# A new static order of steps on all four compute engines of a two-layer attention and expert kernel, without idle products

## What was changed

All four orders are replaced. The three groups of idle products at the start and the one before the last layer (24, 4, 4 and 24 of them) are gone. On PE the own half's lin2 stands before set.ctx_turn1 and other.lin2 before own.hidden/0; expert products go in pairs; the combine transpose (late.comb1_turn) comes after the fifth gate and up plane and the down products go in groups. On POOL own.lin2 stands before the splits. Since set.ctx_rows1 now stands before other.ca on PE, it waits for the copies of the other half's probabilities, whose banks it writes. The arithmetic is the same; late.attn steps that do nothing on DVE are no longer listed. The orders of ACT and DVE are cut below: what is left out follows PE's new order from the middle of the first layer on.

```diff
--- before.py
+++ after.py
@@ -105,73 +105,72 @@
 
 
 PE_ORDER = """
-    set.idle/24/6 own.x_turn set.fold_w set.fold_bias own.fold set.context_kv set.idle/4/3 other.x_turn
-    set.query_keys other.fold own.n1_turn own.scores set.value_out other.n1_turn
-    set.ctx_turn other.scores set.idle/4/0 own.probs_turn own.ca other.probs_turn other.ca set.ctx_rows1 own.n2_turn own.lin1
-    set.ctx_turn1 own.lin2 other.n2_turn other.lin1 own.y_turn own.gate0 own.hidden/0 own.hidden/1 other.lin2 own.out/0
-    own.hidden/2 own.out/1 own.hidden/3 own.out/2 own.hidden/4 own.out/3 own.hidden/5 own.out/4 other.y_turn
-    own.hidden/6 own.out/5 other.gate0 own.hidden/7 own.out/6 other.hidden/0 own.out/7 other.hidden/1
-    other.out/0 other.hidden/2 other.out/1 other.hidden/3 other.out/2 own.lat_turn other.hidden/4
-    other.out/3 own.q_rows other.hidden/5 own.k_rows other.out/4 other.hidden/6 other.out/5 other.hidden/7
-    own.k_turn/0 own.k_turn/1 other.out/6 own.q_turn/0 own.q_turn/1 own.v_rows other.out/7 late.attn/0
-    late.attn/1 other.lat_turn late.attn/2 late.attn/3 other.k_rows late.attn/4 late.attn/5 other.v_rows
-    late.attn/6 other.k_turn/0 other.k_turn/1 late.attn/7 late.attn/8 late.attn/9 late.attn/10 late.attn/11
-    late.attn/12 late.attn/13 late.attn/14 late.attn/15 late.attn/16 late.attn/17 late.wo_first late.attn/18
-    late.wo set.idle/24/5 late.z_turn late.route late.gate_up/0 late.gate_up/1 late.gate_up/2 late.shared late.gate_up/3
-    late.gate_up/4 late.gate_up/5 late.gate_up/6
-    late.comb1_turn late.gate_up/7 late.weights/1 late.weights/2 late.down/1 late.weights/3
-    late.down/2 late.gate_up/8 late.weights/4 late.down/3 late.weights/5 late.down/4 late.gate_up/9 late.weights/6
-    late.down/5 late.weights/7 late.gate_up/10 late.down/6 late.weights/8 late.gate_up/11 late.down/7
-    late.weights/9 late.gate_up/12 late.down/8 late.weights/10 late.gate_up/13 late.down/9 late.weights/11
-    late.gate_up/14 late.down/10 late.weights/12 late.gate_up/15 late.down/11 late.weights/13 late.gate_up/16 late.down/12
-    late.weights/14 late.down/13 late.weights/15 late.down/14 late.weights/16 late.down/15 late.turn_back late.down/16
+    set.fold_w set.fold_bias own.x_turn own.fold set.context_kv set.query_keys own.n1_turn other.x_turn
+    set.value_out other.fold own.scores set.ctx_turn other.n1_turn other.scores own.probs_turn own.ca
+    other.probs_turn own.n2_turn set.ctx_rows1 other.ca own.lin1 own.lin2 other.n2_turn set.ctx_turn1
+    other.lin1 own.y_turn own.gate0 other.lin2 own.hidden/0 own.hidden/1 own.out/0 own.hidden/2 own.out/1
+    own.hidden/3 own.hidden/4 own.out/2 other.y_turn own.out/3 other.gate0 own.hidden/5 own.hidden/6
+    own.out/4 own.out/5 own.hidden/7 own.out/6 own.out/7 other.hidden/0 other.hidden/1 other.hidden/2
+    other.out/0 other.hidden/3 other.out/1 own.lat_turn other.hidden/4 other.hidden/5 other.out/2
+    other.out/3 own.q_rows own.k_rows other.hidden/6 other.hidden/7 other.out/4 other.out/5 own.k_turn/0
+    own.k_turn/1 own.q_turn/0 own.q_turn/1 own.v_rows other.out/6 other.out/7 late.attn/0 late.attn/1
+    late.attn/2 other.lat_turn late.attn/3 other.k_rows late.attn/4 late.attn/5 other.v_rows late.attn/6
+    other.k_turn/0 other.k_turn/1 late.attn/7 late.attn/8 late.attn/9 late.attn/10 late.attn/11 late.attn/12
+    late.attn/13 late.attn/14 late.attn/15 late.attn/16 late.attn/17 late.attn/18 late.wo_first late.wo
+    late.z_turn late.route late.gate_up/0 late.gate_up/1 late.gate_up/2 late.shared late.gate_up/3
+    late.gate_up/4 late.comb1_turn late.gate_up/5 late.gate_up/6 late.weights/1 late.weights/2
+    late.gate_up/7 late.weights/3 late.gate_up/8 late.weights/4 late.weights/5 late.gate_up/9 late.weights/6
+    late.gate_up/10 late.weights/7 late.down/1 late.down/2 late.down/3 late.down/4 late.down/5 late.down/6
+    late.weights/8 late.weights/9 late.gate_up/11 late.weights/10 late.gate_up/12 late.gate_up/13
+    late.weights/11 late.weights/12 late.gate_up/14 late.gate_up/15 late.weights/13 late.down/7 late.down/8
+    late.down/9 late.weights/14 late.weights/15 late.gate_up/16 late.down/10 late.down/11 late.down/12
+    late.down/13 late.down/14 late.weights/16 late.down/15 late.turn_back late.down/16
 """
 
 ACT_ORDER = """
-    own.x_turn other.x_turn set.query_keys own.n1_turn own.scores other.n1_turn set.ctx_turn
-    other.scores own.probs_turn set.split/1 other.probs_turn set.ctx_rows1 own.n2_turn set.ctx_scaled own.lin1 set.split/4
-    set.split/5 set.split/2 other.n2_turn set.split/0 other.lin1 set.split/6 own.y_turn own.hidden/0
-    own.hidden/1 own.hidden/2 own.hidden/3 own.hidden/4 own.hidden/5 set.split/7 other.y_turn own.hidden/6
-    own.hidden/7 set.split/8 other.hidden/0 other.hidden/1 other.hidden/2 set.split/3 other.hidden/3
...
+    own.x_turn set.query_keys set.split/1 other.x_turn own.n1_turn set.ctx_turn own.scores other.n1_turn
+    own.probs_turn other.scores other.probs_turn own.n2_turn set.ctx_rows1 own.lin1 set.ctx_scaled
+    set.split/4 other.n2_turn set.split/5 set.split/2 set.split/0 own.y_turn set.split/6 other.lin1
+    own.hidden/0 own.hidden/1 own.hidden/2 own.hidden/3 other.y_turn own.hidden/4 set.split/7 own.hidden/5
+    own.hidden/6 own.hidden/7 set.split/8 other.hidden/0 set.split/3 other.hidden/1 other.hidden/2
...
 """
 
 POOL_ORDER = """
-    own.x_stats own.fold other.x_stats set.context_kv set.ctx_stats other.fold own.n1_norm set.value_out
-    other.n1_norm own.ca other.ca set.ctx_unit set.ctx_scaled set.split/1 set.split/4 set.split/5
-    set.split/2 own.lin2 own.n3_norm set.b2_parts set.split/0 set.split/6 other.lin2 other.n3_norm
-    set.split/7 set.split/8 own.moe_back set.split/3 own.q_rows own.k_norm other.moe_back
-    other.k_norm set.split/9 late.attn/9 set.split/10 set.split/11 set.split/12 late.wo late.no_norm late.score_low late.gate_up/0
+    own.x_stats other.n1_norm own.n1_norm set.context_kv own.fold other.x_stats set.ctx_stats other.fold
+    own.ca set.ctx_unit other.ca set.ctx_scaled own.lin2 set.split/1 set.split/4 own.n3_norm set.value_out
+    set.split/5 set.split/2 set.split/0 other.lin2 other.n3_norm set.split/6 set.split/7 set.split/8
+    set.b2_parts own.moe_back set.split/3 own.q_rows own.k_norm other.moe_back late.attn/9 other.k_norm
+    set.split/9 set.split/10 set.split/11 set.split/12 late.wo late.no_norm late.gate_up/0 late.score_low
     late.gate_up/1 late.gate_up/2 late.gate_up/3 late.gate_up/4 late.gate_up/5 late.gate_up/6
 """
 
 DVE_ORDER = """
     own.x_stats own.x_norm set.fold_w set.fold_bias own.fold set.context_kv other.x_stats own.n1_norm
-    other.x_norm set.bias_halves set.context_v set.ctx_stats other.fold own.scores set.value_out other.n1_norm
-    set.ctx_norm own.probs set.consts other.scores own.ca other.probs own.n2_norm
-    other.ca set.ctx_unit set.ctx_rows1 set.ctx_halves own.lin1 other.n2_norm own.lin2 set.ctx_turn1 own.n3_norm set.b2_parts
-    own.y_norm other.lin1 set.shift own.y_turn own.gate0 other.lin2 own.out/0 own.out/1 other.n3_norm
-    own.out/2 own.out/3 other.y_norm own.out/4 other.y_turn own.out/5 other.gate0 own.out/6 own.out/7
-    own.moe_back other.out/0 other.out/1 own.lat_norm other.out/2 own.lat_turn other.out/3 own.q_rows
-    own.k_rows other.out/4 own.k_low/0 own.q_unit/0 other.out/5 own.q_unit/1 own.k_low/1 own.q_low/0
-    own.q_low/1 own.k_norm other.out/6 own.q_turn/0 own.q_turn/1 other.out/7 other.moe_back late.attn/0
...
+    other.x_norm set.context_v set.bias_halves set.ctx_stats other.fold set.ctx_norm own.scores
+    other.n1_norm set.value_out own.probs other.scores own.ca other.probs own.n2_norm set.ctx_unit
+    set.ctx_rows1 other.ca own.lin1 other.n2_norm own.lin2 set.consts set.ctx_halves own.n3_norm
+    set.ctx_turn1 own.y_norm other.lin1 set.b2_parts set.shift own.gate0 own.y_turn other.lin2 other.n3_norm
+    own.out/0 other.y_norm own.out/1 own.out/2 own.out/3 other.gate0 own.out/4 own.out/5 other.y_turn
+    own.out/6 own.out/7 own.moe_back own.lat_norm other.out/0 other.out/1 own.lat_turn other.out/2
+    other.out/3 set.split/9 own.q_rows own.k_rows own.k_low/0 own.q_unit/0 own.k_low/1 own.q_unit/1
+    own.q_low/0 other.out/4 own.q_low/1 own.k_norm other.out/5 own.q_turn/0 own.q_turn/1 other.out/6
...
 """
 
 
@@ -535,6 +534,7 @@
                     pe.wait_ge(ctx_feat, 1)
                     src = ctx_nT[:, :, :].rearrange("p j m -> p (j m)")
                     pe.wait_ge(qk_ready, 2)
+                    pe.wait_ge(attn0_act[OTHER], PT1_READY)
                     mm(bank(1, SA), src, W("Wk"), start=True, stop=True).then_inc(ctx1_psum, 1)
                     pe.wait_ge(vp_ready, 1)
                     mm(bank(1, SB_), src, W("Wv"), start=True, stop=True).then_inc(ctx1_psum, 1)
```

(44 more changed lines are left out.)

## The computation

```python
x = x + L0_xattn(layernorm(x), ctx)      # diagonal self-attention (= a linear map), cross-attention over 32
                                         # context rows with 8 heads, 128-512-128 ReLU layer, 3 layernorms
x = x + L0_ffn(layernorm(x))             # 8 experts 128-128-128, top 2 by score, ReLU
x = x + L1_xattn(ctx, layernorm(x), mask)  # queries from x, keys and values from ctx and all 512 rows of x,
                                         # 8 heads of 64, unit-length q and k, softmax, Wo, layernorm
x = x + L1_ffn(layernorm(x))             # 32 experts 128-64-128, 4 of 8 groups, top 6, SiLU gate, shared expert
```

## Baseline

| | |
|---|---|
| time, median of 3 runs | 163.87 us (162.57 to 163.98) |
| the profiled execution | 163.53 us, span 161.7 us on core 6 (cores 157.5 to 161.7) |
| granted clock by core | 0.863 (core 6) to 0.935 (core 3) |
| busy, core 6: PE / DVE / ACT / POOL | 129.4 / 86.3 / 71.8 / 60.2 us |
| idle products (L507) | 56 of 256 columns, 9.5 us of PE |
| PE clock, 40 slices of 4.04 us | 9965569959857656999998799999999985899999 |
| PE busy, 40 slices | 7765856398185779888694979999999949989993 |

### Profiler output for the unedited kernel

The page is one execution under the profiler, slowest core; times in us unless marked ns, Lnnn a source line. Parts: engine busy times, 40 slices in busy tenths (PEclk is TensorE's granted clock), DMA queues, the critical chain, the costliest instruction groups (busy, mean ns, idle before and its releaser), DMA issues.

```text
span 161.7 us, 2416 instructions; the slowest of 8 cores (157.5 to 161.7 us)
## 1 busy us (share of the span) xinstructions
PE 129.4 (80%) x845; PEld 102.6 (63%) x845; DVE 86.3 (53%) x284; ACT 71.8 (44%) x147; POOL 60.2 (37%) x83
## 2 busy tenths in 40 slices
PE   7765856398185779888694979999999949989993
PEld 5452634384084559777463857898998837757872
DVE  6363666524044790989679661812132548346762
ACT  3000213214235321366396848996774518632320
POOL 3112140105879590166463730198420114530000
PEclk9965569959857656999998799999999985899999
DMA  5996998000000000000000000000000000000001
GB/s 124 244 323 231 357 298 309 3 0 0 0 0 0 3 0 4 0 0 2 2 0 4 0 0 0 4 0 0 0 4 0 0 0 0 4 2 0 2 4 32
DMA packets 2239, 7.91 MB, mean 49 GB/s; under 512 B 561, under 2 KB 1249, under 8 KB 1842
## 3 DMA queue, kind: packets, MB, share of 16 engines
q1 hardware_dynamic: 1888, 7.64, 14.7%
q10 hardware_dynamic: 338, 0.10, 0.3%
HBM read 7.61 MB, written 0.13 MB: 48 GB/s over the span
## 4 chain that ended last, share of the span: by engine, by line
PE 51%; DVE 22%; POOL 10%; issue 6%; ACT 5%; DMA 3%; DVEq 0%; SPq 0%; POOLq 0%; ACTq 0%
PE PS L692 8%; PE PS L561 6%; PE PS L802 4%; PE PS L499 4%; PE PS L501 4%; PE PS L500 4%; DMA s_slab<-slab 3%; DVE s_X L1345 3%; DVE s_stat L1237 3%; POOL s_rstd L1058 3%; DVE s_nrm L1250 3%; PE PS L745 2%; PE PS L746 2%; PE PS L584 2%; PE PS L488 2%
## 5 line engine op out<-in xcount | busy, mean ns | idle before, releaser
L1058 POOL TENSOR_TENSOR s_rstd<-s_mv,s_mhalf 128x2 f32<-128x2 f32 x14 | 9.9, 707 | 43.3 <-DVE s_mv L1244 43.3
L953 ACT ACTIVATE s_pr<-PS,s_shift,s_rnk 128x256 f32<-128x256 f32 x32 | 16.2, 561 | 4.0 <-PE PS L746 4.0
L692 PEld LDWEIGHTS PS<-s_vt,s_pr 128*128 128x128 f32 x128 | 15.8, 192 | 1.0 <-issue 0.2
L692 PE MATMUL PS<-s_vt,s_pr 128*128 128x65 f32 x128 | 16.4, 271 | 0.0
L889 ACT ACTIVATE s_er<-PS,s_slab 128x256 f32<-128x256 f32 x16 | 7.5, 470 | 9.7 <-PE PS L501 9.7
L982 ACT ACTIVATE s_er<-PS 128x256 f32<-128x256 f32 x17 | 6.5, 384 | 11.4 <-PE PS L501 10.8
L1073 POOL TENSOR_TENSOR s_nnk<-s_ssk,s_mhalf 128x8 f32<-128x8 f32 x4 | 6.6, 1653 | 12.0 <-DVE s_ssk L1373 11.9
L1237 DVE BATCH_NORM_STATS2 s_stat<-PS 128x6 f32<-128x128 f32 x12 | 2.9, 284 | 14.9 <-PE PS L564 9.3
L499 PE MATMUL PS<-s_xh,s_gbuf 128*128 128x256 f16 x34 | 10.4, 306 | 0.0
L507 PE MATMUL PS<-s_still 128*128 128x256 f16 x56 | 9.5, 342 | 1.0 <-DVE s_still L1473 1.0
L500 PE MATMUL PS<-s_xl,s_gbuf 128*128 128x256 f16 x34 | 10.3, 303 | 0.0
(11 more groups left out here) (256 smaller groups left out, 340.0 us busy)
## 6 DMA issues: line engine op xcount, KB each, us to landing
s_gbuf<-slab SPq DMA_DIRECT2D x1, 2176.0 KB, 18.7
s_slab<-slab SPq DMA_DIRECT2D x1, 1360.0 KB, 21.9
s_slab<-slab SPq DMA_DIRECT2D x1, 1024.0 KB, 11.9
s_slab<-slab SPq DMA_DIRECT2D x1, 768.0 KB, 8.0
s_RW<-rows SPq DMA_DIRECT2D x1, 532.0 KB, 6.7
s_slab<-slab SPq DMA_DIRECT2D x1, 516.0 KB, 9.7
s_slab<-slab SPq DMA_DIRECT2D x1, 404.0 KB, 5.6
s_X<-x SPq DMA_DIRECT2D x2, 128.0 KB, 4.1
```

Source lines behind the costliest of these rows:

```text
L692: last = mm(PV[g][t][:, h % HG * DV:(h % HG + 1) * DV], both(pr[:, n % SLOTS, :], j)[:, tile(t)], vt[:, 2 * kp + j, h, :], start=False, st ...
L953: last = nc.scalar.activation(both(pr[:, k % SLOTS, :], j), both(SIM[SIM_BANK[k]], j), ACT.Exp, bias=shift[:, :], scale=rnk[:, hf, t, hd:h ...
L1058: g.tensor_tensor(rstd[:, s, :], mv[:, s, :, 1], mhalf[:, 0:NT], ALU.pow).then_inc(rstd_ready[s], 1)
```

## Timing with the edit

The kernel now needs 5.3% less time.

The kernel after takes 155.03 us (median of 4 runs, 154.28 to 157.94) against 163.92 us before: 8.9 us less, ratio 0.9468 with a 95% interval of 0.9383 to 0.9554.

What follows compares the result with a forecast made beforehand. PE was held up by its own order, with POOL's fifth split bounding the first expert product. Sum: 163.9 - 2 (first expert product) - 1.5 (expert stage) - 0.5 (combine transpose) + 1 (idle products) = 160.9 us, range 157.0 to 165.0.

Steps and rivals of the forecast that it cites:

- the term for the expert stage: The other half's second product, about 4.5 us, moves ahead of the experts into PE's idle time; perhaps 1.5 us survives.
- The terms at the first expert product: Split chain on POOL runs with fewer waits and ends near 57 us, so the first expert product gains 2 us.
- the 1 us for the idle products: Loss charged for removing PE's idle products: 0.5 us at the start and 0.5 us at the end.
- The stall of 3.93 us: PE idles before the own half's second product until context keys can be turned; removal takes 4 us or more off that half.
- The bound named: The first expert product needs the fifth split; POOL works on the splits from 43.58 to 58.94 us, before PE's 59.27.
- The earlier combine transpose: In the last layer, the combine transpose two planes earlier gives about 0.5 us.
- The way to slower: Without idle products the clock halves through most of 20 to 40 us: 3 us early, 3 late, ending at 166 us.
- The added wait: The extra wait costs nothing, since the next product waits for the same copy.

## Review

### Why the prediction had the direction right and the size too small

The prediction was 160.9 us, made of 2 us at the first expert product, 1.5 us in the expert stage, 0.5 us in the last layer, and 1 us lost by dropping the idle products. The measured time was 155.03 us against 163.92 us before.

**The step that failed** is the term for the expert stage: of a product of about 4.5 us that leaves it, 1.5 us were said to survive. The stage fell by 5.4 us (27.0 to 21.6 us). The terms at the first expert product (2 us, measured 2.6) and in the last layer (0.5 us, measured 1.1) were nearer, and the 1 us for the idle products did not show in the time.

**Main cause.** The new order of the first layer, on all engines together, makes the kernel faster. With the old order from the experts on, and with the idle products, that part alone took 154.4 to 157.7 us in four runs, and its trace runs level with that of the kernel after (key turn at 77.9 and 77.8 us, PE's end at 149.1 and 149.4 us). It works in two ways. A whole product, the other half's second linear layer, runs ahead of the experts instead of between them: the stage from the first expert product to the own key turn falls from 27.0 to 21.6 us. And short steps that the first layer waits for are no longer queued behind weight splits, so that this product fits in ahead without delaying the experts: their first product comes at 56.3 and not at 58.9 us. Together this is 8.0 us at the key turn (85.8 to 77.8 us, median of the cores). From there to the turn of z after loses 1.1 us, up to the first gate product another 0.3 us, and the last layer gives back 1.1 us, which is 7.7 us at the end of the median core.

**The stall of 3.93 us was real, and not what was paid for.** The prediction took as first cause that PE waits with the own half's second product until the context keys can be turned, and gave 2 us to its removal, since the fifth split bounds the first expert product. Undone alone in the kernel before, on all four engines, it moved that product from 45.8 to 41.2 us and the time not at all (ratio 1.003, interval 0.999 to 1.007). The bound named was the right one: the fifth split still ended at 58.1 us in the median of the cores, 0.34 us ahead of the first expert product, because POOL waited 2.06 us for the own half's variance before the first split. Two queues held the path back as well. A power of 0.7 us on POOL stood behind the fourth split, and DVE waited 4.92 us for it; and PE waited 4.47 us for features from ACT. The prediction read what POOL does between the first and the fifth split as one block that must be passed, and did not ask what else stands in POOL's queue behind the block. Page "PSUM — Partial Sum Buffer" of the Trainium skill, section "Engine vs sequencer instructions", says that the queues of ScalarE, VectorE and GpSimdE are strictly first in, first out; the trace with both second products early agrees, with the variance ready at 50.8 us and its power begun at 55.67, right behind the split.

**The 2 us came another way.** The prediction let POOL start the splits at about 45 us and end the fifth near 57 us. In the kernel after the first split starts at 42.8 us and the fifth ends at 55.1 us (medians of the cores). POOL can start so early because both things ahead of the splits come earlier: the normalisation of the context keys starts at 33.9 and not 38.3 us, and the own half's second product runs at 38.7 us, where the prediction had it near 41. The row of the kernel before:

```profile
...
38.76 1.64 POOL L1028 TENSOR_TENSOR s_nnc<-s_ssc,s_mhalf 128x8 f32<-128x8 f32 x1 [0.85 <-DVE s_ssc L1210]
...
```

The prediction did not time the key chain, which starts from the context rows that the new order moves ahead of the other half's attention output.

**The step that stood out of sight was on ACT.** ACT computes the other half's normalised features, and they stood behind ACT's halves of the splits, which themselves wait for POOL. PE waited 4.47 us for them, while the late power reached PE as a wait of 1.16 us. In the first layer the prediction looked at the queues of PE and POOL alone. Freeing the power and the features, two moves, on top of both early products took the first expert product from 62.6 to 57.7 us; putting the two back in the kernel after took it from 56.3 to 60.9 us and cost 2.8 us (ratio 0.964 against 0.947, intervals that just touch). Which of the two is worth how much no run shows; by the waits of PE it is mostly the features.

**The term for the expert stage was mis-sized.** The prediction moved 4.5 us of PE out of the stage and let 1.5 us survive, since DVE has much to do there. Measured were 5.4 us (27.0 to 21.6 us). With both second products early and the old order of the experts the stage took 22.3 us, so 4.7 us go with the moved product and hardly any with the experts in pairs; with the old order from the experts to the attention put back in the kernel after the time was 154.6 us, no slower than 155.0. Not all of the 4.7 us is the product itself: the granted clock in the stage, median of the cores, was 0.94 before, 0.98 with the product moved and 1.00 after, and no run separates the two. DVE was 80% busy there, and still not the bound. This is the stretch of the kernel before, and three of its waits between 59 and 86 us (us in total, times, longest us):

```profile
...
70.00:80.00 10.00, 7.67 (x65) 6.72 (x66) 8.02 (x32) 5.60 (x13) 6.23 (x7) 1.00 0.01 2
...
```

```profile
ACT s_er L889 <- PE PS L501: 9.7, 9, 4.3
...
DVE s_stat L1237 <- PE PS L564: 3.8, 1, 3.8
...
PE PS L644 <- DVE s_X L1345: 1.6, 3, 0.8
...
```

ACT waits 9.7 us for PE, and DVE 3.8 us for the moved product itself. PE sat idle for 4.1 us of the stage before (median of the cores) and for 2.5 us after, and its busy time in it fell from 21.8 to 18.0 us.

**Last layer.** The earlier combine transpose was put at 0.5 us. The last layer fell by 1.1 us in the traces (24.48 to 23.34 us, from the first gate product to PE's end), and with its old order put back in the kernel after it took 25.5 us and the run 1.0% longer, with overlapping intervals. The direction is shown by the traces of all kernels (24.5 us or more in seven with the old order, 23.6 us or less in four with the new one), the size is between 1 and 2 us. The down products in groups are part of the same new order, so the transpose alone was not measured.

**Idle products.** The charge of 1 us did not show in the time: with the 56 products put back in the kernel after the ratio was 0.950 (0.939 to 0.961) against 0.947. In that profile the median core was 2.8 us faster, the slowest not. On the median core the charge was too small: the first expert product came 1.7 us earlier with them (54.6 and 56.3 us), and the stretch from the turn of z to PE's end took 24.7 us and not 25.4. The granted clock between the turn of z and the first gate product was 1.00 with them and 0.50 without (median of the cores). Why the slowest core did not gain stays open.

**The way to slower** did not come about: the granted clock of the slowest core was 0.83 in 20 to 30 and in 30 to 40 us, against 0.86 and 0.83 before, and not half. Its price was also small for its own numbers: 13.4 us of PE at 0.85, all run at half speed, would have added up to 9.4 us (an estimate from these two numbers) and not 3.

**The added wait.** It was said to cost nothing. In the kernel after the context rows wait 0.42 us for the copies; no run measured it alone.

**What stays open.** The parts do not sum exactly. The kernel before with both products early, the two steps freed and the context rows early has a ratio of 0.962, and 0.947 needs the order of the start (first scores 0.8 us earlier and own second product 2.0 us earlier in the median core), and the last layer. The early context rows by themselves moved the first expert product of the median core from 57.7 to 57.4 us only: the key chain started 1.3 us earlier, but POOL waited for the own half's variance before the first split.

### What to carry to other kernels

In a kernel whose engines run fixed orders, removing one stall is worth only what the next queue lets through: before pricing it, follow the step's result to its next three or four consumers and look at what stands ahead of each in that engine's queue. Short steps on the path (here a power of 0.7 us and an activation of 0.6 us) belonged ahead of long side work, the splits of weights, even though that side work had a deadline. And when a product leaves a stage, ask who waits for whom in it: here the others waited for PE, and the whole duration of the product came out, with DVE 80% busy beside it.

### What the runs showed of the hardware

The column of the granted clock can read 1.00 where the products run at the lower level. In the kernel after, which has no idle products, the stretches 0 to 10 and 10 to 20 us read 1.00, and the timeline of PE there shows:

```profile
...
17.93 0.42 PE L585 MATMUL PS<-s_bias_rows,s_ones 128*128 128x256 f16 x1
...
18.68 0.27 PE L585 MATMUL PS<-s_bias_rows,s_ones 128*128 128x256 f16 x1
...
23.20 0.42 PE L585 MATMUL PS<-s_bias_rows,s_ones 128*128 128x256 f16 x1
...
```

The same product takes 0.42 us at 17.93 and 0.27 us at 18.68. At 23.20 us it takes 0.42 us again, and there the column reads 0.50. So PE ran at 1.2 GHz up to about 18 us, and the column showed this as full. Two rows of a float16 product of 128 columns, of the kernel before, with its idle products, and of the kernel after:

```profile
9.07 0.22 PE L564 MATMUL PS<-s_bias_rows,s_ones 128*128 128x128 f16 x1
...
9.22 0.31 PE L564 MATMUL PS<-s_bias_rows,s_ones 128*128 128x128 f16 x1
```

It takes 0.22 us at 9.07 us before and 0.31 us at 9.22 us after, though the column reads 0.96 and 1.00 over these 10 us. So the idle products did bring the clock up sooner. Page "TensorE: Matmul & The Clock Gate" of the Trainium skill, section "What's actually happening", says that the throttled state is the default and activity releases it; the durations of 0.42 and 0.27 us agree with that. For a comparison of clocks at the start of a kernel the durations of equal products are the safer reading.
